# Image tokens finished pixel by pixel, image mixing shared by two engines, smaller batches of text statistics, and two weight maxima moved to the end of the attention

### What does this kernel compute?

```
h = patches(x) @ W.T + b + pos_emb          # 32 x 16 image tokens of 256
h = concat([h, txt], axis=1)                # with 128 text tokens: 32 x 144 x 256
# attention (RWKV): xn = layernorm(h), xs = xn one token later
xm = xn * time_mix + xs * (1 - time_mix)
k, v, r = xm @ Wk.T, xm @ Wv.T, xm @ Wr.T
k = exp(min(k, 60));  kv = k * v
wkv, wk = scan(kv), scan(k)                 # S_t = decay * S_(t-1) + y_t, out = first_w * y_t + S_(t-1)
h = h + (sigmoid(r) * (wkv / wk)) @ Wo.T
# feed-forward on layernorm(h), each activation rounded to 16 bits with the maximum of the
# whole tensor as its scale, each weight to 4 bits with one scale per block of 32 inputs
h = h + ffn(layernorm(h), w_gate, w_up, w_down)
```

### Which lines change?

- The last two of the six rows of token matmuls are done pixel group by pixel group, the position term goes in earlier, and the transposes of the first text group come after the first pixel group. DVE takes image statistics two groups at a time, and ACT, not DVE, copies the four image tiles out of PSUM.
- Half 0 of the image mixing stays on ACT and POOL; for half 1, DVE does the two scalings, as before, and now the addition too.
- Text statistics come in eight batches of two chunks, where it was five batches of two to four: chunks 6 to 15 are done inside steps 0 to 9, where it was chunks 10 to 15 in steps 0 to 5.
- On POOL, the rounding of the first feed-forward weight (two passes) and its product with the scales move from ahead of the image mixing into step 0, behind the numerator. The ratio pass stays ahead.
- Maxima of the second and third feed-forward weight move on DVE from the head to the last steps' normalisations; their reciprocals come after the scale of x.
- The loads are reordered: gate weight, text, projections, text, then the other two weights.

```diff
...
 LN1_LOADS = ((0, 2), (2, 6), (6, NCH))
-LN1_BATCHES = ((0, 2), (2, 6), (6, 10), (10, 13), (13, NCH))
+LN1_BATCHES = ((0, 2), (2, 4), (4, 6), (6, 8), (8, 10), (10, 12), (12, 14), (14, NCH))
...
             load_txt(0)
-            for n, weight in enumerate((wg, wu, wd)):
+            sp.dma_start(raw_ffn[0], wg).then_inc(S["ffn_in0"], 16)
+            load_txt(1)
+            sp.dma_start(proj_all, proj).then_inc(S["attn_in"], 16)
+            load_txt(2)
+            for n, weight in ((1, wu), (2, wd)):
                 sp.dma_start(raw_ffn[n], weight).then_inc(S[f"ffn_in{n}"], 16)
-            sp.dma_start(proj_all, proj).then_inc(S["attn_in"], 16)
-            load_txt(1)
-            load_txt(2)
...
-            def weight_integers(n):
-
+            def weight_ratios(n):
                 wb = raw_ffn[n].rearrange("p (k b) -> p k b", b=BLK)
...
                 nc.gpsimd.tensor_tensor(wb, wb, by_block(brec, n), ALU.mult).then_inc(S["wratio"], 1)
+
+            def weight_integers(n):
                 pool.wait_ge(S["wratio"], n + 1)
...
                 m, a = plain(xm[v // CH % 3][v % CH], v), am[v % 4]
-                pool.wait_ge(S["am_ready"], turned(v) + 1)
+                pool.wait_ge(S["am_ready"], stirred(v))
                 if image(v):
...
                 else:
+                    pool.wait_ge(S["am_seed_one"], 1)
                     nc.gpsimd.tensor_copy(segments(a, v)[:, :, 0], seeds[:, 2, v % CH, of_group(v)]).then_inc(S["am_seed"], 1)
-                pool.wait_ge(S["am_seed"], v + 1)
-                pool.wait_ge(S["ax_ready"], turned(v) + 1)
+                pool.wait_ge(S["am_seed"], mixes(v))
+                pool.wait_ge(S["ax_ready"], stirred(v))
                 nc.gpsimd.tensor_tensor(m, m, shifted(a, v), ALU.add).then_inc(S["xm_ready"], 1)
...
             rsqrt_txt(0)
-            weight_integers(0)
-            rsqrt(1, 0, PX, ("ve_img", "rs_img"), 1)
-            weight_products(0)
+            weight_ratios(0)
+            rsqrt_txt(1)
+            rsqrt(1, 0, 2, ("ve_img", "rs_img"), 1)
+            rsqrt(1, 2, PX, ("ve_img", "rs_img"), 2)
             mix(0)
-            mix(1)
-            rsqrt_txt(1)
+            mix(2)
             clamp(0)
-            mix(2)
-            mix(3)
+            rsqrt_txt(2)
             for v in range(NV):
...
                 denominator(v)
+                if v == 0:
+                    clamp(1)
+                    mix(3)
                 numerator(v)
...
                     seed(v + 2)
-                if v + 1 < NV:
+                if v == 0:
+                    weight_integers(0)
+                    weight_products(0)
+                if 0 < v < NV - 1:
                     clamp(v + 1)
...
                     mix(v + 4)
-                if v in (0, 3, 6):
-                    rsqrt_txt({0: 2, 3: 3, 6: 4}[v])
+                if v in (1, 3, 5, 7, 9):
+                    rsqrt_txt((v + 5) // 2)
             for c in range(NV - 3, NALL):
...
             for n in range(1, 3):
+                weight_ratios(n)
                 weight_integers(n)
...
-            def tok(f):
-
-                for g in range(PX):
+            def tok(f, pixels=range(PX)):
+                for g in pixels:
                     last = nc.tensor.matmul(PSUM[:, g, 0:C], tok_in[:, f, C + g * P:C + (g + 1) * P], tok_in[:, f, 0:C],
-                                            start=(f == 0), stop=False)
+                                            start=(f == 0), stop=(f == KT - 1))
+                return last
...
                 for g in range(PX):
-                    nc.tensor.matmul(PSUM[:, g, 0:C], sel, pos_bias[0:PX + 1, g, :], start=False, stop=True).then_inc(S["tok_psum"], 1)
+                    nc.tensor.matmul(PSUM[:, g, 0:C], sel, pos_bias[0:PX + 1, g, :], start=False, stop=False)
...
                 if turned(v) >= 2:
-                    pe.wait_ge(S["ax_ready"], {0: 1, 1: 2, 4: 3}.get(v, v))
+                    pe.wait_ge(S["ax_ready"], {0: 1, 1: 2, 4: 3}.get(v, v - 1))
                 for k in range(GSEQ):
...
             def project_k(v):
-                pe.wait_ge(S["xm_ready"], CH * (v // CH + 1))
+                pe.wait_ge(S["xm_ready"], mixes(CH * (v // CH) + 1) if v >= CH else mixes(0))
+                if v < CH:
+                    pe.wait_ge(S["xm_one"], 1)
                 if v >= 1:
...
             warm_up(WARM[0], zeros)
-            for f in range(KT):
+            for f in range(KT - 2):
                 if f % 2 == 0:
...
                 tok(f)
-            tok_pos()
-
-            pe.wait_ge(S["ident"], 16)
+                if f == 1:
+                    tok_pos()
+            pe.wait_ge(S[f"tok_in{KT // 2 - 1}"], 16)
+            for g in range(PX):
+                for f in range(KT - 2, KT):
+                    last = tok(f, (g,))
+                last.then_inc(S["tok_psum"], 1)
+                if g == 0:
+                    pe.wait_ge(S["ident"], 16)
+                    t1(2)
+                    t1(3)
+
             pe.wait_ge(S["ones"], 1)
...
             nc.tensor.transpose(PSUM[0:1, O_BANK, 0:P], wloc[:, 0:1], ident[:]).then_inc(S["wrow"], 1)
-            t1(2)
-            t1(3)
             pe.wait_ge(S["wmax"], 1)
...
                     project_v(v + 1)
-                if v == 0:
+                if v == 1:
                     prep(0, NLATE - 1)
...
             wo(NV - 2)
-            pe.wait_ge(S["ax_ready"], NV)
+            pe.wait_ge(S["ax_ready"], stirred(NV - 1))
             wo(NV - 1)
...
                 if c < ICH:
-                    act.wait_ge(S["nm_img"], 1)
-                    act.wait_ge(S["img_h"], PX)
+                    act.wait_ge(S["nm_img"], c + 1)
                     normalise(xn[c], lambda s: PSUM[:, c * SEQS + s, 0:C], 1, SEQS * c, S["xn"])
...
                 act.wait_ge(S["t1"], turned(v) + 1)
-                if v >= 4:
-                    act.wait_ge(S["xm_ready"], v - 3)
+                if v == 4:
+                    act.wait_ge(S["xm_ready"], mixes(0))
+                if v == 5:
+                    act.wait_ge(S["xm_one"], 1)
+                if v >= 6:
+                    act.wait_ge(S["xm_ready"], mixes(v - 4))
                 if v >= 6:
...
             a2(3)
+            for g in range(PX):
+                act.wait_ge(S["st_img"], g + 1)
+                nc.scalar.copy(XQ[:, NCH * 2 * C + g * C:NCH * 2 * C + (g + 1) * C], PSUM[:, g, 0:C]).then_inc(S["img_h"], 1)
             a1(0)
...
-            def weight_steps(n):
+            def weight_maxima(n):
                 dve.wait_ge(S[f"ffn_in{n}"], 16)
...
                 link(nc.vector.tensor_reduce(wloc[:, n:n + 1], bmax[:, n, :], AX.X, ALU.max))
+
+            def weight_reciprocals(n):
                 nc.vector.reciprocal(brec[:, n, :], bmax[:, n, :]).then_inc(S["wloc"], 1)
...
                 dve.wait_ge(S["omt_ready"], 1)
-                src, a, x = PSUM[:, t_bank(v), :], tokens(am[v % 4], v), plain(xm[g % 3][h], v)
+                src, of, x = PSUM[:, t_bank(v), :], am[v % 4], plain(xm[g % 3][h], v)
                 src = src.rearrange("p (x s y) -> p x s y", x=PX, y=PX)
-                a, x = (t.rearrange("p s (y x) -> p x s y", x=PX) for t in (a, x))
-                dve.wait_ge(S["am_ready"], turned(v))
-                nc.vector.tensor_scalar(a, src, omt[:, h:h + 1], None, ALU.mult).then_inc(S["am_ready"], 1)
-                dve.wait_ge(S["ax_ready"], turned(v))
-                nc.vector.tensor_scalar(x, src, chan[:, 2, h:h + 1], None, ALU.mult).then_inc(S["ax_ready"], 1)
+                a, by = (t.rearrange("p s (y x) -> p x s y", x=PX) for t in (tokens(of, v), x))
+                link(nc.vector.tensor_scalar(a, src, omt[:, h:h + 1], None, ALU.mult))
+                link(nc.vector.tensor_scalar(by, src, chan[:, 2, h:h + 1], None, ALU.mult))
+                nc.vector.tensor_copy(seeds[:, 2, v, :], segments(of, v)[:, :, NIMG]).then_inc(S["am_seed_one"], 1)
+                nc.vector.tensor_tensor(x, x, shifted(of, v), ALU.add).then_inc(S["xm_one"], 1)
...
             text_variance(0)
-            weight_steps(0)
             text_means(0)
-            weight_steps(1)
+            weight_maxima(0)
+            weight_reciprocals(0)
+            dve.wait_ge(S["txt_in1"], 16)
+            text(*LN1_BATCHES[1])
+            text_variance(1)
+
+            def pixels(a, b, count):
+                dve.wait_ge(S["tok_psum"], b)
+                spread(1, a, [PSUM[:, g, 0:C] for g in range(a, b)], ("st_img", "mv_img"))
+                variance(1, a, b, "ve_img")
+
+            pixels(0, 2, 1)
+            text(LN1_BATCHES[2][0], LN1_BATCHES[2][0] + 1)
+            pixels(2, PX, 2)
+            negated_means(1, 0, 2, "rs_img", "nm_img", 1)
             dve.wait_ge(S["wrow"], 1)
             nc.vector.tensor_reduce(wmax[:], PSUM[0:1, O_BANK, 0:P], AX.X, ALU.max).then_inc(S["wmax"], 1)
-
-            dve.wait_ge(S["tok_psum"], PX)
```

(44 more changed lines are left out.)

### Where does the old version spend its time?

One profiled execution on the slowest core, in us unless ns is written; L12 is line 12 of the kernel. 1 busy time (PEld: TensorE's weight loads), 2 busy tenths in 40 slices (PEclk: granted clock), 3 DMA queues, 4 the chain that ended last, 5 costly groups with the idle time before them and its releaser, 6 DMA issues.

```text
span 530.5 us, 7323 instructions
## 1 busy us (share of the span) xinstructions
PE 481.0 (91%) x2358; PEld 290.6 (55%) x2358; DVE 450.7 (85%) x632; ACT 332.5 (63%) x438; POOL 170.8 (32%) x185
## 2 busy tenths in 40 slices
PE   8689499899999997699999699999998995999996
PEld 7554355556565667444444344444433442888886
DVE  2889999999999997599999989999889989555552
ACT  2426756868776554555554789997599775534330
POOL 0667787898988672193000000000000000000000
PEclk9889799999999998799999899999999898799999
DMA  8900010000110100000000000000000001145333
GB/s 333 423 4 0 1 41 20 34 27 20 41 40 20 41 20 37 25 1 0 0 0 0 2 0 0 1 0 0 1 0 0 0 0 40 41 120 157 120 129 108
DMA packets 11874, 24.49 MB, mean 46 GB/s; under 512 B 1221, under 2 KB 5957, under 8 KB 11466
## 3 DMA queue, kind: packets, MB, share of 16 engines
q1 hardware_dynamic: 11552, 24.12, 12.6%
q10 hardware_dynamic: 298, 0.09, 0.1%
HBM read 14.77 MB, written 9.44 MB: 46 GB/s over the span
## 4 chain that ended last, share of the span: by engine, by line
PE 35%; DVE 22%; ACT 4%; issue 2%; DVEq 0%; POOL 0%; ACTq 0%
PE PSUM L636 18%; PE PSUM L714 14%; DVE gmax L1346 6%; DVE BIG L1356 5%; DVE gmax L1318 3%; DVE gmax L1313 2%; PE PSUM L565 2%; ACT WORK L993 1%; DVE WORK L1363 1%; ACT WORK L997 1%; DVE gmax L1420 1%; PE PSUM L546 1%; DVE BIG L1168 1%; DVE BIG L1415 1%; ACT BIG L753 0%
## 5 line engine op out<-in xcount | busy, mean ns | idle before, releaser
L636 PE MATMUL PSUM<-XQ,WT 128*128 (+1 forms) x936 | 208.1, 385 | 9.7 <-ACT WORK L997 4.6
L636 PEld LDWEIGHTS PSUM<-XQ,WT 128*128 128x128 f16 x936 | 92.5, 99 | 124.7 <-issue 10.7
L516 PE MATMUL PSUM<-BIG 128*128 128x512 f32 x216 | 98.0, 593 | 1.3 <-POOL BIG L405 1.3
L714 PE MATMUL PSUM<-WT,XQ 128*128 128x256 f16 x648 | 72.1, 275 | 0.0
L714 PEld LDWEIGHTS PSUM<-WT,XQ 128*128 128x128 f16 x648 | 63.9, 99 | 8.2 <-issue 0.2
L469 POOL PARTITION_ALL_REDUCE tot<-amax x3 | 1.1, 357 | 201.0 <-DVE amax L1260 201.0
L516 PEld LDWEIGHTS PSUM<-BIG 128*128 128x128 f32 x216 | 39.7, 190 | 38.6 <-issue 37.4
L1168 DVE RECIPROCAL BIG<-BIG 128x512 f32<-128x512 f32 x18 | 59.9, 3330 | 0.1
L907 ACT COPY BIG<-PSUM 128x512 f32 (+1 forms) x54 | 31.5, 584 | 33.0 <-PE PSUM L636 33.0
L1022 ACT ACTIVATE WORK<-BIG,sc 128x1536 int16 (+1 forms) x17 | 26.7, 1574 | 34.2 <-DVE XQ L1457 34.2
L1118 DVE TENSOR_TENSOR_SCAN WORK<-PSUM,WORK 128x256 f32<-128x256 f32 x64 | 44.5, 738 | 4.0 <-issue 3.3
(11 more groups left out here) (147 smaller groups left out, 743.2 us busy)
## 6 DMA issues: line engine op xcount, KB each, us to landing
h_scratch<-WORK SPq DMA_DIRECT2D x18, 256.0 KB, 2.0
XQ<-h_scratch SPq DMA_DIRECT2D x18, 256.0 KB, 2.6
out<-WORK SPq DMA_DIRECT2D x16, 256.0 KB, 2.2
XQ<-in_txt SPq DMA_DIRECT2D x1, 2560.0 KB, 22.0
BIG<-in_tokx SPq DMA_DIRECT2D x3, 768.0 KB, 6.8
BIG<-in_proj SPq DMA_DIRECT2D x1, 1024.0 KB, 14.1
XQ<-in_txt SPq DMA_DIRECT2D x1, 1024.0 KB, 16.1
BIG<-in_wg SPq DMA_DIRECT2D x1, 768.0 KB, 10.0
```

The source lines that it names most:

```text
L516: last = nc.tensor.matmul(PSUM[:, bank, :], projT[n][:, ih, oh * P:(oh + 1) * P], x[ih], start=(ih == 0), stop=(ih == CH - 1))
L636: last = nc.tensor.matmul(PSUM[:, m, :], wT[a][:, ih, m * P:(m + 1) * P], xq[:, bass.ds(j, 1), 2 * b:2 * b + 2, ih, :].rearrange("p j r t ...
L714: last = nc.tensor.matmul(PSUM[:, p, s * C:(s + 1) * C], op[p][b][:, m, s * P:(s + 1) * P], wdT[a][:, m, :], start=(m == 0 and k == 0), st ...
```

### How long did it take before?

| what | value |
| --- | --- |
| measured time | 529.98 us median of 3 (529.35 to 532.13) |
| the profiled execution's own time | 532.35 us, its span 530.5 us |
| DVE busy in 30 to 40, 40 to 50, 50 to 60 us | 9.72, 9.73, 9.27 us |
| DVE busy in 90 to 110, 110 to 130, 130 to 150, 150 to 170, 170 to 190 us | 19.12, 19.27, 19.32, 19.07, 19.30 us |
| POOL busy in the same five | 16.43, 16.53, 17.51, 17.50, 14.66 us |
| PE, DVE, ACT, POOL over the span | 91%, 85%, 63%, 32% |
| transfers | 304 GB/s in 0 to 10 us, 422 in 10 to 20, 283 in 20 to 30, none in 30 to 40 |

### What was predicted before the run?

DVE's work plus its waits was taken to bound the attention's end: 3 us of lead less 4 us of work owed, about 1 us later, feed-forward unchanged. So 530 + 1 gave 531.0 us, range 526.5 to 534.5.

### What happened to the run time?

Slower: a run takes 1.9% more time than it did.

The changed kernel takes 540.81 us (median of 4 runs, 539.53 to 542.73) against 530.71 us, a ratio of 1.0187 with a 95% interval of 1.0162 to 1.0211: 10.1 us slower. Its profiled execution took 542.73 us, span 540.9 us; that of before 532.35 us, span 530.5 us. Both lie some 2 us above their medians, so their traces can be set side by side. One thing differs: the profiled execution after had a mean granted clock of PE of 0.942, its other three runs had 0.956 (539.53, 539.83 and 541.78 us), so standstills of PE and what follows them may in part be this execution's own.

A forecast was written before the change was run, and what follows sets the result against it.

The forecast's parts named there:

- DVE's work plus its waits: From 11 us to the end of step 17, DVE hardly rests; PE, ACT and POOL matter only where DVE waits.
- First scan at 34 to 35 us: Head of the kernel: DVE's first scan was to start at 34 to 35 us in place of 38.67.
- POOL's weight work in step 0: Two rounding passes and product, 5.7 us, ahead of step 1's denominator at about 52 us; reciprocal about 52, not 55.06.
- the lead of 3 us: At step 1: 3 us gained by the earlier reciprocal, set against 4 us of text statistics still owed.
- Four chunks of text statistics more in the steps: In the full steps: four chunks still to be done, 1.0 us each with the aggregation, 4 us of work owed.
- The smaller batches count as a few tiny operations: Their tiny operations were counted in added DVE work, some 1.5 us together with the mixing's addition and its seed.
- The moved maxima: Attention's end: weight maxima costing 2.1 us each meet an idle time of 2.04 us and one like it; 0.3 us later.
- the sum of 530 + 1: Whole kernel: 530 us plus about 1 us later at the attention's end, feed-forward unchanged, gives 531.0 us.
- The other side: POOL catches up or mixing ends earlier, so 5.8 us off DVE is nearly all gained: 525 us; faster by over 0.5%, chance 0.3.

### Why was the prediction wrong?

The forecast was 531.0 us with a range of 526.5 to 534.5, no real change; measured were 540.8 us against 530.7. The main cause: the change puts more work on POOL inside the steps, at places where POOL's next result is waited for. Five power operations of 1.0 us, one at the end of each odd step from 1 to 9 ahead of the quotient, cost 5.2 us: with these moved behind the denominator, where POOL idles, and DVE's small products that use them behind a scan, the kernel took 535.6 us. The rounding of the first weight inside step 0 cost 3.8 us: with it ahead of the image mixing the kernel took 537.0 us. With both it took 532.4 us. The kernel before pays for three larger power operations at the same place, so the 5.2 us are the price of the place and not a difference to that kernel; with the statistics of chunks 6 to 15 put back as they were, and so with three such operations and four chunks fewer in the steps, the kernel took 534.4 us.

- **DVE's work plus its waits set the end of the attention.** Right about the engine. The trace after has the ten microseconds on DVE's own list. But a part of them is neither work nor wait: it lies in instructions that took longer while POOL was busy, and the forecast had no term for that.
- **First scan at 34 to 35 us in place of 38.67.** Right: 34.07 us. The reciprocal of step 0 came 4.7 us earlier.
- **POOL's weight work in step 0, 5.7 us, would let the reciprocal of step 1 start at about 52 us, 3 us early.** The mechanism was right, the size was short: it started at 55.16 us, no earlier than before, and the lead of 3 us that the sum carried on did not exist. The product took 3.63 us, not 2.78: it began at 47.68 us, while a scan with two inputs in SBUF ran on DVE until 48.74 us. A copy of POOL ahead took 1.21 us in place of 0.21. These two make 1.9 of the 3.1 us by which the step missed; for the rest the forecast gives no working to compare with. With the weight's rounding ahead of the image mixing the reciprocal of step 1 started at 52.27 us.
- **Four chunks of text statistics more in the steps, 1.0 us each.** Right for the instructions (0.74 us for the statistics, 0.25 for the aggregation): with the power operations in POOL's gap, the way from the reciprocal of step 1 to that of step 17 was 150.9 us against 146.8 before, 4.1 us more, and a step with a chunk took 9.9 us where one without took 8.75. That the total is so near to 4 is partly luck: 1.1 us more in step 13, where small products of DVE were held, stand against 1.3 us that the kernel before had lost in the same way in step 7.
- **The smaller batches count as a few tiny operations.** This step failed, and it is the largest. They were summed as work on DVE, and their power operations on POOL have no term: the forecast let POOL matter only where DVE waits for it. POOL's idle time lies ahead of its numerator, and the operation was put ahead of its quotient. The quotient came 1.0 us later in the even steps 2 to 10. DVE's addition on 128x2 elements then met it and took 1.20 to 1.22 us in steps 4, 6, 8 and 10, where it took 0.17 to 0.23 before. PE, which needs the quotient, stood 3.7 and 3.3 us; its granted clock was 0.60 and 0.66 over 5 us behind (between the full 2.4 GHz and 1.2 GHz), and behind the second of these DVE waited 1.3 us, through ACT and POOL, in step 12. The same way took 156.8 us, 5.9 us more than with the operations in the gap. The price could have been read before: the kernel before has three such operations at the same place, and behind the one at the end of step 6 a small product of DVE took 1.24 us in place of some 0.16, and the step 10.06 us in place of 8.75.
- **The moved maxima, 0.3 us.** A little over, and the sum of 530 + 1 had dropped it: from the last reciprocal to the first gate matmul it took 22.16 us, where it was 22.09.
- **The other side as named was POOL catching up, 525 us.** It did not come. The side that was missing was a slower one, by the place in the step at which POOL takes its added work.

That DVE is held by the instruction that POOL has in flight, for some forms of instruction only, was tested by making the variance with a reduction in place of an addition of a constant: in the same place, 0.08 us behind the start of POOL's quotient, it took 0.16 us. The kernel took 539.2 us, a gain too small for these runs to tell from none, since the next instruction of a held form met POOL's denominator and took 1.20 us. The Trainium skill, page SBUF — State Buffer, section "Who interferes with whom", says that VectorE's instructions in a mode with two ports or with two inputs in SBUF share a pair of ports with GpSimd (those with two inputs against its instructions that read SBUF), that the one that comes second blocks fully until the first ends, and that a reduction never contends on this chip. The traces here agree: the copy ended at 51.35 us and POOL's product at 51.31, the addition at 103.62 and POOL's quotient at 103.60, and the reduction was not held (0.16 us).

With the statistics of text chunks 6 to 15 as before and the weight's rounding ahead of the mixing, the kernel took 530.4 us, ratio 0.9986 (0.9962 to 1.001). So the rest of the new beginning neither gains nor loses time that these runs can tell. Where its lead of 2.3 us in the profile at step 1 goes in the medians stays open: its profiled execution was below its median and that of the kernel before above its own. How the 5.2 us divide between held instructions and PE's standstills stays open too, since no run took away one without the other. An estimate from the starts of the reciprocals: with the operations in the gap, steps 2, 6, 8 and 10 were 0.8 to 1.0 us shorter each, which is what the held instructions had taken, step 4 was 1.9 and step 12 1.0 us shorter, and step 13 1.1 us longer. So the held instructions are the larger part. The wait of 1.1 us in step 4 is not explained: it comes ahead of both standstills, PE's standstill of 4.2 us in step 2 had a like of 3.3 us in the kernel before with no such wait behind it, and the kernel with only the statistics of chunks 6 to 15 put back had it as well.

### What carries over to other kernels?

An engine with idle time in every step of a pipeline is not free: ask where in the step its idle time lies, and put added work there and not ahead of a result that another engine waits for. The same five operations cost 5 us at the end of odd steps and next to nothing in the gap (steps with one took 9.87 to 9.90 us there, those without 9.85 or 9.86). Look first whether the kernel at hand has such an operation already: its price can be read there. When VectorE and GpSimd both work on SBUF, compare the end of an unusually long tiny VectorE instruction with the end of GpSimd's instruction: if they agree, the one was most likely held by the other; mending one instruction hands the wait to the next. And when work leaves the front of a kernel for its steady steps, count it at full price there, against the idle time that it leaves behind.

### What did the runs show of the hardware?

- A DVE instruction of 0.15 to 0.19 us (TENSOR_SCALAR, COPY or SCALAR_TENSOR_TENSOR) took up to 1.24 us behind a POOL instruction of 1.26 to 1.28 us, and 2.58 us behind one of 3.63 us. BATCH_NORM_STATS2 (0.74 us for two), TENSOR_REDUCE (0.66 us) and RECIPROCAL (3.33 us) kept their times beside POOL's instructions.
- Scans whose first input was in PSUM took 1.39 us for two from step 3 on (1.32 to 1.39 in step 2); those with both inputs in SBUF, one by one and about twice as long (128x544), took 1.23 to 2.03 us.
- It works the other way round as well: POOL's product took 3.63 us in place of 2.78 when a DVE scan with two inputs in SBUF was running as it came, and a copy of POOL took 1.21 us in place of 0.21, ending with a DVE scan at 44.51 us.
- In the kernel with the variance made by a reduction, PE stood 3.19 us and then took 2.07 us for four matmuls with 256 columns that otherwise took 1.03, and the granted clock of the 5 us from 145 us on was 0.50.
